# Two-layer transformer on eight cores: four PSUM banks for max tiles and three for the rest, dealt out by a written list, under a new order

## The chip, the cores and the metric

One Trainium2 chip; the kernel runs on 8 of its cores. Each core takes 4 of the 32 batches and needs nothing from the others. The metric is the device time of one execution in microseconds, that of the slowest core. The engines of a core are TensorE (PE, with its weight loads as PEld), VectorE (DVE), ScalarE (ACT), GpSimd (POOL) and SyncE (SP), whose queue issues most DMAs. PSUM, where PE writes its results, has 8 banks of 128 x 512 fp32.

## The reference

`x` is [32, 512, 256] in fp32. Two pre-norm layers of width 256 with 16 heads of 16:

```python
x = x + L0_attn(layernorm(x))   # one shared key and value head, softmax over all 512 keys
x = x + L0_ffn(layernorm(x))    # 256 x 256 in fp8 with two scales, bf16 bias
x = x + L1_attn(layernorm(x))   # 16 key and value heads, causal, ALiBi slopes
x = x + L1_ffn(layernorm(x))    # 256 x 256, W plus a low-rank product, fp32 bias

# attention, for each head
scores = q @ k.T * scale        # layer 1: + slope * (key - query), later keys -inf
out = softmax(scores) @ v       # then @ w_out.T over all heads
```

## The kernel before, in words

**Scores twice.** For each batch and layer the scores are computed two times. A *max tile* (`max`, 64 for each layer and batch; in layer 1 of 512, 384, 256 or 128 columns) is one matmul with 128 queries in the rows; DVE reads the row maximum out of its PSUM bank (L831 in layer 0; in layer 1 a masked maximum, L1669). When 16 are done, DVE splits the maxima in two bf16 parts (`split`), PE transposes them (`m`), ACT copies them out, and two DMAs put them as two more rows into `q_op`, so that the second computation subtracts the maximum by itself. An *exp tile* (`exp`, 64 and 40 for each batch) is the transposed scores, keys in the rows; ACT takes the exponential out of PSUM into `probs` (L606, L1448), and PE multiplies that with the values (`pv`). `otr`, `ont` and `out` turn the heads' output and multiply by the output weights; `xt`, `qk`, `kv`, `v` make queries, keys and values; `ft` and `ffn` are the feed-forward part.

**Splits.** fp32 operands are kept as two fp32r parts, upper and lower: `cut_x`, `split_qk`, `split_kv`, `cut_ont`, `cut_ft` are such splits (a TENSOR_SCALAR and a TENSOR_TENSOR, L724 and L726 in layer 0, L1608 and L1610 in layer 1). They run on POOL, as the normalisations (`norm1`, `norm2`, L718 and others) and the fp8 steps do; the steps in the set `ON_VECTOR` (layer, kind, k, batch) run on DVE instead. `exponent` (L871, L874) is a step of the fp8 rounding that is always DVE's.

**The order.** `ORDER` is one long written list of step names, a plus for layer 1; `joint_order` gives each name its next batch and number. Every engine goes through the same list and does what is its own, each in its own queue, so the list sets the order on every engine, and semaphores alone tie the engines together. Names such as 3.12 in this text mean batch 3, max tile 12. `warm`, `fill` and `keep` are matmuls on idle data that keep PE busy at the start and at the end.

**PSUM.** One bank holds the sums of `pv` (`ps_pv`). Max tiles go round three banks (`ps_max`), all other PE results round four (`ps_rest`), each ring in the order of the list over both layers. `joint_order` notes for each tile its bank and the tile that had it last; `wait_bank` in `tensor` lets PE wait, before the tile's first matmul, until DVE or ACT has emptied that one:

```python
    def wait_bank(pe, kind, c, k):
        earlier = banks[L, kind, c, k][1]
        if earlier:
            layer, *last = earlier
            pe.wait_ge(taken[layer][last[0]], last[1] * PER[layer][last[0]] + last[2] + 1)
```

**SP's part.** SP issues the loads of `q_op` (queries, and at L379 the rows of maxima), the loads and stores of batches, and `park` (L1153): the split weights of layer 1, made during layer 0, are put by in DRAM, since their place is needed, and `first` (L1157) fetches them again before layer 1's first `qk` (L1376).

Of the kernel before, what the change touches and what calls it, by code (L numbers as in the profile page):

```python
# [76 lines left out]
5*warm norm1 warm load_q load_k 3*warm split_kv zero warm load_x 3*warm load_q 4*warm load_q cut+ load_k load_x  # L77
load_m load_q 2*warm load_m 2*load_k load_q norm1 3*warm load_m warm load_q warm load_m warm 2*load_q load_m 2*warm
load_x raw+ clear+ weights xt 2*warm xt park+ 3*warm qk 2*warm kv qk warm lora+ warm 2*max 2*fill max 2*fill stat1
3*fill max fill 2*max 3*fill max stat1 fill max 4*fill 2*max fill stat1 2*fill max fill load_m max fill stat1 max  # L80
2*fill load_q 3*fill load_res max cut_x split_qk fill split_qk cut_x fill max weights 3*fill 2*max v fill xt max
3*fill max 2*fill max cut_x fill 2*max cut_x 2*fill max xt fill max 2*fill split max 3*fill max 2*fill split_kv fill
m fill 2*max 2*fill|fill|max|fill kv max split_qk fill max fill stat1 fill max split 2*fill|exp|fill exp fill norm1
2*max load_k exp qk 3*max|exp m max exp split_qk exp 2*max 3*exp max exp max pv exp max cut_x 2*exp 2*max pv exp max
stat1 max exp pv exp stat1 max 2*exp max exp max split pv 2*exp|max cut_x load_res max stat1 qk max exp 2*max load_m
split_qk exp pv max exp max v max m exp 2*max exp otr max 2*exp max pv 2*max|exp|max exp load_q exp max exp pv exp
2*max exp max load_m exp pv exp split 3*max exp m pv 2*exp max otr xt exp load_k max 2*exp 2*max|exp max pv
2*exp|max exp split pv 2*max|exp cut_ont m pv 2*exp|max max cut_ont xt exp split_kv exp 2*max exp max exp pv
3*exp|max pv max exp norm1 max 2*exp load_q exp max stat1 exp max pv exp max 2*exp max split exp max pv exp otr exp
stat1 max m pv 2*max 2*exp max stat1 qk stat1 load_q pv 2*max|exp max otr exp max kv exp 2*max exp ont max exp  # L90
load_m max exp max ont 2*max|exp pv max exp norm2 over 2*max|exp exp pv load_m max split exp max out stat2 m stat2
out max exp load_q max exp max stat2 exp stat2 pv 2*exp 3*max exp qk 2*max exp pv split load_m 2*exp|max exp pv exp
exponent exp 3*max exp pv load_k xt load_k otr store m 2*exp max magic max otr xt exp max v max exp max split_qk exp
pv 2*exp 3*max 2*exp pv max ft 3*exp|max pv fp8 split 2*exp|max max exp pv max m exp 2*max exp max ffn ont 2*max|exp
2*exp 2*max exp pv exp 2*max 2*exp max pv otr max 2*exp 2*max qk 2*exp 2*max load_q exp pv exp split max 2*exp max
cut_x max pv exp split_qk cut_x 2*max exp kv max exp max pv m max split_kv exp max exp otr finish exp 2*max exp pv
# [1880 lines left out]
```

## Time and profile before

| | |
|---|---|
| median of 3 runs | 525.53 us (524.92 to 525.98) |
| the profiled execution | 523.86 us |
| its span on the slowest core, core 5 | 522.0 us |
| spans of the 8 cores | 513.0 to 522.0 us |
| granted PE clock, mean, core 5 | 0.951 of full speed |
| busy, core 5 | PE 493.8, DVE 402.9, ACT 303.5, POOL 232.5 us |
| where the stages lie, core 5 | start to 71 us; layer 0 to about 288; layer 1 alone from about 330 to 500; end |

The span is from the first to the last instruction of the core, and the execution takes 1.86 us more. An engine is busy where one of its instructions runs; idle time in front of an instruction is put down to what released it. PE's weight loads run beside its matmuls, so a wait of a weight load is not yet a pause of PE. A granted clock of 1 is 2.4 GHz, of 0.5 1.2 GHz.

### The profile page before, as it was taken

The numbers are of one execution on the slowest core, as the hardware profiler recorded it, in microseconds if no ns is written. First come the engines' busy times: TensorE is split into PE (matmuls) and PEld (weight loads), VectorE is DVE, ScalarE is ACT, GpSimd is POOL, SyncE is SP. The second block draws the span as 40 slices with busy tenths as digits, with TensorE's granted clock in tenths as the row PEclk, the third lists the DMA queues.
The fourth block names the chain that finished last, engine by engine and source line by source line (L and its number), as shares of the span: only waits on it lengthen the run. The fifth ranks groups of instructions, "written<-read, shape, count | busy, mean of one in ns | idle before, by whom it ended". The sixth has DMA issues, their size and how long they took to land.

```text
span 522.0 us, 10511 instructions; the slowest of 8 cores (513.0 to 522.0 us)
## 1 busy us (share of the span) xinstructions
PE 493.8 (95%) x3558; PEld 280.4 (54%) x3558; DVE 402.9 (77%) x1120; ACT 303.5 (58%) x576; POOL 232.5 (45%) x275
## 2 busy tenths in 40 slices
PE   7797999999989998999999889999999999999988
PEld 3343444444544454354644565556676667666674
DVE  5189699898899889898576787798866868888144
ACT  1200287987668767788577343676665665566720
POOL 3278414115680345565684457410747233510433
PEclk9767699999999999899999996999999999999999
DMA  5431221463212024245779974554914554411111
GB/s 127 137 79 38 72 48 33 63 254 72 80 39 34 12 54 113 54 137 108 118 97 152 116 95 68 100 173 63 121 46 62 84 84 63 63 46 40 43 41 41
DMA packets 29965, 42.72 MB, mean 82 GB/s; under 512 B 3990, under 2 KB 18604, under 8 KB 29644
## 3 DMA queue, kind: packets, MB, share of 16 engines
q1 hardware_dynamic: 28280, 40.32, 40.7%
q10 hardware_dynamic: 1632, 1.73, 1.2%
q8 instruction: 29, 0.48, 0.5%
q14 instruction: 24, 0.20, 0.2%
HBM read 15.03 MB, written 6.95 MB: 42 GB/s over the span
## 4 chain that ended last, share of the span: by engine, by line
PE 74%; DVE 12%; POOL 4%; DMA 3%; issue 3%; ACTq 2%; ACT 1%; SPq 0%; DVEq 0%; POOLq 0%
PE ps_pv L499 9%; PE ps_rest L1313 8%; PE ps_pv L1335 8%; PE ps_rest L478 7%; PE ps_rest L1345 6%; PE ps_max L465 6%; PE ps_max L1285 6%; DVE maxima L831 5%; PE ps_rest L1376 4%; PE ps_rest L557 2%; ACTq L1429 2%; PE ps_rest L1307 2%; DMA xin<-in_x 2%; PE ps_rest L536 2%; PE ps_rest L1361 2%
## 5 line engine op out<-in xcount | busy, mean ns | idle before, releaser
L831 DVE TENSOR_REDUCE maxima<-ps_max 128x1 f32<-128x512 f32 x256 | 160.8, 682 | 16.8 <-PE ps_max L465 16.3
L606 ACT ACTIVATE probs<-ps_rest 128x512 f32<-128x512 f32 x256 | 136.1, 605 | 28.6 <-PE ps_rest L478 25.0
L1669 DVE CUSTOM_DVE_ANT_0 ps_max<-ps_max,mask 128x512 f32<-128x512 f32 (+3 forms) x256 | 120.3, 516 | 34.9 <-PE ps_max L1285 33.8
L1448 ACT ACTIVATE probs<-ps_rest 128x512 f32<-128x512 f32 x160 | 86.2, 611 | 42.2 <-PE ps_rest L1313 38.3
L465 PE MATMUL ps_max<-k_op,q_op 62*128 62x512 f32 x256 | 103.5, 487 | 7.3 <-DVE maxima L831 6.0
L478 PE MATMUL ps_rest<-q_op,k_op 64*128 64x512 f32 x256 | 92.9, 449 | 0.0
L1285 PE MATMUL ps_max<-k_heads,q_op 62*128 62x512 f32 (+3 forms) x256 | 76.3, 375 | 3.9 <-DVE maxima L1669 3.5
L1313 PE MATMUL ps_rest<-q_op,k_heads 64*128 64x512 f32 (+3 forms) x256 | 74.2, 372 | 0.0
L499 PE MATMUL ps_pv<-probs,v_op 128*32 128x512 f32 x512 | 69.4, 613 | 0.0
L465 PEld LDWEIGHTS ps_max<-k_op,q_op 62*128 62x128 f32 x256 | 45.7, 197 | 40.7 <-DVE maxima L831 29.8
L478 PEld LDWEIGHTS ps_rest<-q_op,k_op 64*128 64x128 f32 x256 | 42.3, 187 | 41.3 <-ACT probs L606 22.0
L1285 PEld LDWEIGHTS ps_max<-k_heads,q_op 62*128 62x128 f32 x256 | 41.4, 186 | 26.5 <-DVE maxima L1669 17.0
L1313 PEld LDWEIGHTS ps_rest<-q_op,k_heads 64*128 64x128 f32 x256 | 40.7, 188 | 0.0
L1669 DVE DVE_READ_ACCUMULATOR2_ANT maxima<- 128x1 f32 x256 | 36.4, 142 | 0.0
L1579 POOL TENSOR_SCALAR neg_mean<-meanvar 128x2 f32<-128x2 f32 (+1 forms) x12 | 3.1, 262 | 65.3 <-DVE meanvar L1709 56.0
L1307 PE MATMUL ps_rest<-identb,maskb 64*128 64x128 bf16 x192 | 27.1, 221 | 0.4 <-ACT probs L1448 0.4
L1376 PE MATMUL ps_rest<-xT,w_qk 128*128 128x512 f32 x96 | 27.1, 423 | 0.0
L447 PE MATMUL ps_pv<-xo 64*128 64x512 bf16 x64 | 25.7, 553 | 0.0
L1643 POOL TENSOR_SCALAR o_cols<-o_half 128x512 fp32r<-128x512 f32 x10 | 6.2, 619 | 39.3 <-issue 25.3
L1608 POOL TENSOR_SCALAR qparts<-qf 128x512 fp32r<-128x512 f32 x14 | 8.9, 633 | 32.5 <-issue 22.1
L1335 PE MATMUL ps_pv<-probs,v_first 128*32 128x512 f32 (+3 forms) x256 | 23.2, 455 | 0.0
L724 POOL TENSOR_SCALAR kparts<-kvf 32x512 fp32r<-32x512 f32 x4 | 2.4, 609 | 43.1 <-ACT kvf L664 43.1
(182 smaller groups left out, 827.9 us busy)
## 6 DMA issues: line engine op xcount, KB each, us to landing
q_op<-qparts SPq DMA_DIRECT2D x48, 128.0 KB, 3.8
q_op<-qparts SPq DMA_DIRECT2D x24, 256.0 KB, 6.4
k_heads<-qparts SPq DMA_DIRECT2D x24, 256.0 KB, 7.5
w_parts<-k_heads SPq DMA_DIRECT2D x1, 2560.0 KB, 9.9
xin<-in_x SPq DMA_DIRECT2D x4, 512.0 KB, 3.7
xres<-in_x SPq DMA_DIRECT2D x4, 512.0 KB, 4.6
x_mid<-xo SPq DMA_DIRECT2D x4, 512.0 KB, 4.6
xin<-x_mid SPq DMA_DIRECT2D x4, 512.0 KB, 4.8
```

Source lines behind the costliest of these rows:

```text
L465: pe.matmul(ps_max[:, bank("max", c, k), :], q_op[rows, cp, h % HALF, i * P:(i + 1) * P], k_op[rows, cp, :], start=True, stop=True).then_i ...
L478: pe.matmul(ps_rest[:, bank("exp", b, p), :], k_op[at:at + KB, par, T * P:(T + 1) * P], q_op[at:at + KB, par, s % HALF, :], start=True, st ...
L499: mm = pe.matmul(ps_pv[VW * j:VW * (j + 1), q0:q0 + nq], v_op[:, cp, T, 0, :], probs[:, (NT * n + T) % RING, j, 0:nq], start=(T == 0), sto ...
L606: act.activation(probs[:, n % RING, j, :], ps_rest[:, bank("exp", b, p), :], ACT.Exp).then_inc(ps_out["exp"], 1)
L831: dve.tensor_reduce(at, ps_max[:, bank("max", c, k), :], AX.X, ALU.max).then_inc(ps_out["max"], 1)
L1285: pe.matmul(ps_max[:, bank("max", c, k), 0:keys], q_op[rows, cp, h % HALF, i * P:(i + 1) * P], k_op[rows, cp, h % HALF, 0:keys], start=Tru ...
L1307: pe.matmul(blocks[:, 0:gap + 1:gap, queries], maskb[rows, half, :], identb[rows, at:at + HALF_ROWS].unsqueeze(1).to_broadcast([HALF_ROWS, ...
L1313: mm = pe.matmul(whole[:, block_at * P:block_at * P + nq], k_op[at:at + KB, par, head, T * P:(T + 1) * P], q_op[at:at + KB, par, head, q0: ...
L1335: mm = pe.matmul(ps_pv[VW * j:VW * (j + 1), q0:q0 + nq], v_op[cp][:, T, quad * QUAD + j, :], in_probs(len(GROUPS) * n + group, T, j), star ...
L1376: mm = pe.matmul(ps[:, :], w_qk[:, wp, kt, k * P:(k + 1) * P], xT[:, xp, kt, :], start=(n == 0), stop=(n == len(TERMS) - 1))
L1448: act.activation(probs[:, m % RING, row, :], ps_rest[:, bank("exp", b, p), :], ACT.Exp).then_inc(ps_out["exp"], 1)
L1669: dve.tensor_tensor_reduce(row, row, mask[:, S - keys:S], 1.0, LOWEST, ALU.add, ALU.max, at).then_inc(ps_out["max"], 1)
```

## The change

The eight banks are divided anew: four for max tiles, three for the rest, one for `pv`. The bank of each tile is no longer counted round but read from a list `BANKS`, a digit for each tile in the order of the list; for max tiles the digits still go round the four, for the rest they leave the round of three in 56 of 596 places. `ORDER` is written anew as a whole, with the same steps. 14 more steps are in `ON_VECTOR` and two fewer. The wait for the warm-up matmuls moves to max tile 0. The names and lines of the functions are otherwise the same; in the changed kernel they stand 16 lines lower.

```diff
-MAX_BANKS, REST_BANKS = 3, 4
+BANKS = """
+01201012301230123012230012301123012230102301120231210012101223001122031200112320012102312012013021022301012230102101
...
+"""
+MAX_BANKS, REST_BANKS = 4, 3
...
     banks, last = {}, {}
-    slots = {"max": 0, "rest": 0}
-    sizes = {"max": MAX_BANKS, "rest": REST_BANKS}
+    places = iter(int(digit) for digit in "".join(BANKS.split()))
     for L, c, kind, k in order:
         if kind in PER[L]:
             ring = "max" if kind == "max" else "rest"
-            n = slots[ring] % sizes[ring]
-            slots[ring] += 1
+            n = next(places)
             banks[L, kind, c, k] = n, last.get((ring, n))
             last[ring, n] = L, kind, c, k
...
-            if (c, k) == (0, MAX_BANKS - 1):
+            if (c, k) == (0, 0):
                 pe.wait_ge(parked["warmed"], parked["warm"])
...
-bias+ ft+ keep+ load_res+ 3*keep+ ft+ 2*ffn+ load_res+ store+ 2*keep+ bias+ 2*keep+|store+ store+ 14*keep+
+norm2+ keep+ load_op+ load_res+ norm2+ 2*keep+ ft+ 2*store+ keep+ load_res+ ft+ 2*ffn+ keep+ bias+ 2*store+ 2*keep+
+bias+ keep+ store+ 8*keep+ store+ 4*keep+
```

`ON_VECTOR`, the difference alone:

```diff
+    (0, "cut_ont", 0, 2), (0, "cut_ont", 0, 3), (0, "cut_ont", 1, 0), (0, "cut_ont", 1, 2),
+    (0, "cut_x", 1, 3), (0, "norm1", 0, 2), (1, "cut_x", 0, 0), (1, "norm1", 0, 3),
+    (1, "split_qk", 0, 0), (1, "split_qk", 0, 2), (1, "split_qk", 1, 0), (1, "split_qk", 2, 0),
+    (1, "split_qk", 2, 2), (1, "split_qk", 3, 2),
-    (0, "split_qk", 1, 2), (1, "cut_x", 1, 2),
```

What the new list moves is seen in the engines' own orders. First PE in layer 0, batch 3, before: L465 is a max tile, L478 an exp tile, L499 a pv tile (four matmuls), L514 an m tile. The first max row is 3.9, the next 3.10 and 3.11, the last 3.12.

```order
L499 MATMUL ps_pv<-probs,v_op 32x512 [waits exp_out_0]
L514 MATMUL ps_rest<-identb,maxima 8x128 [waits m_split_0,exp_out_0]
...
L465 MATMUL ps_max<-k_op,q_op 128x512 [waits max_out_0]
L478 MATMUL ps_rest<-q_op,k_op 128x512 [waits exp_out_0]
L465 MATMUL ps_max<-k_op,q_op 128x512 [waits max_out_0] x2
L478 MATMUL ps_rest<-q_op,k_op 128x512 [waits exp_out_0] x2
L499 MATMUL ps_pv<-probs,v_op 32x512 [waits exp_out_0]
L499 MATMUL ps_pv<-probs,v_op 32x512 x3
L465 MATMUL ps_max<-k_op,q_op 128x512 [waits max_out_0]
```

The same place of the changed kernel: the max rows are 3.8, 3.9, 3.10, 3.11 and, four at once, 3.12 to 3.15.

```order
L481 MATMUL ps_max<-k_op,q_op 128x512 [waits max_out_0]
L494 MATMUL ps_rest<-q_op,k_op 128x512 [waits exp_out_0]
L481 MATMUL ps_max<-k_op,q_op 128x512 [waits max_out_0]
L494 MATMUL ps_rest<-q_op,k_op 128x512 [waits m_out_0]
L481 MATMUL ps_max<-k_op,q_op 128x512 [waits max_out_0]
L515 MATMUL ps_pv<-probs,v_op 32x512 [waits exp_out_0]
...
L494 MATMUL ps_rest<-q_op,k_op 128x512 [waits exp_out_0] x2
L515 MATMUL ps_pv<-probs,v_op 32x512 [waits pv_copied_0,exp_out_0]
...
L494 MATMUL ps_rest<-q_op,k_op 128x512 [waits exp_out_0] x2
L494 MATMUL ps_rest<-q_op,k_op 128x512 [waits exp_out_0,m_loaded_odd_0]
L481 MATMUL ps_max<-k_op,q_op 128x512 [waits max_out_0] x4
```

Between 3.12 and the tile whose bank it takes (3.9 before, 3.8 now) stood three exp tiles and one pv tile; now eight exp tiles and two pv tiles.

On DVE at the same place, before, the exponent step (L871, L874) stands behind three maxima, of which the last is 3.8:

```order
L845 TENSOR_REDUCE maxima<-maxima 128x16
L831 TENSOR_REDUCE maxima<-ps_max 128x1 x3
L871 TENSOR_SCALAR magic_0<-z_0 128x1024
L874 TENSOR_SCALAR magic_0<-magic_0 128x1024
L831 TENSOR_REDUCE maxima<-ps_max 128x1 x6
```

In the changed kernel it stands behind five, of which the last is 3.7:

```order
L905 RECIPROCAL recip<-ps_rest 128x16
L910 TENSOR_TENSOR o_rows<-ps_rest,recip 128x4x64
L847 TENSOR_REDUCE maxima<-ps_max 128x1 x5
L887 TENSOR_SCALAR magic_0<-z_0 128x1024
L890 TENSOR_SCALAR magic_0<-magic_0 128x1024
```

So the step comes one maximum earlier in the row of batch 3's maxima.

Last PE at the change of layers, before: L1285 is a max tile of layer 1 (1.0, tiles 43 to 46: 128, 512, 384 and 256 columns), L1307 and L1313 an exp tile, L1356 an m tile, L1345 a values projection.

```order
L1285 MATMUL ps_max<-k_heads,q_op 128x128 [waits max_out_1]
L1285 MATMUL ps_max<-k_heads,q_op 128x512 [waits max_out_1]
L1307 MATMUL ps_rest<-identb,maskb 128x2x64 [waits qk_out_1]
...
L1313 MATMUL ps_rest<-q_op,k_heads 128x256 x2
L1356 MATMUL ps_rest<-identb,maxima 8x128 [waits m_split_1,exp_out_1]
L1356 MATMUL ps_rest<-identb,maxima 8x128 x3
L1285 MATMUL ps_max<-k_heads,q_op 128x384 [waits max_out_1]
L1285 MATMUL ps_max<-k_heads,q_op 128x256 [waits max_out_1]
L1345 MATMUL ps_rest<-w_v,xT 128x256 [waits x_cut_1_1,x_cut_0_1,exp_out_1]
```

The same tiles of the changed kernel, from 46 (256 columns) over 47 (128); L1351 is a pv tile and L1392 a qk block.

```order
L1301 MATMUL ps_max<-k_heads,q_op 128x256 [waits max_out_1]
L1372 MATMUL ps_rest<-identb,maxima 8x128 [waits m_split_1,exp_out_1]
L1372 MATMUL ps_rest<-identb,maxima 8x128 x3
L1351 MATMUL ps_pv<-probs,v_first 32x512 [waits pv_copied_0,v_out_1,exp_out_1]
L1351 MATMUL ps_pv<-probs,v_first 32x512 x3
L1301 MATMUL ps_max<-k_heads,q_op 128x128 [waits max_out_1]
L1392 MATMUL ps_rest<-xT,w_qk 128x512 [waits x_cut_1_1,x_cut_0_1,exp_out_1]
L1392 MATMUL ps_rest<-xT,w_qk 128x512 x5
L1351 MATMUL ps_pv<-probs,v_first 32x384 [waits exp_out_1]
```

Tile 46 had the bank of 43 and has that of 42; an m tile, a pv tile, a qk block and another pv tile now stand between it and tile 48. On SP's queue `park` (L1153, in the changed kernel L1169) moves from behind the first load of maxima of batch 1 to between the first and the second load of maxima of batch 3; the fetch stands right behind that second load.

## Rows read from the trace of the kernel before

**Rows 1.** Page, engine totals: busy us, share of the span, instructions.
```profile
PE 493.8 (95%) x3558; PEld 280.4 (54%) x3558; DVE 402.9 (77%) x1120; ACT 303.5 (58%) x576; POOL 232.5 (45%) x275
```

**Rows 2.** Windows by stage: start, end, length, busy us of each engine, clock, DMA.
```profile
71.00:288.00 217.00, 211.12 (x1387) 100.93 (x1390) 186.70 (x397) 163.88 (x315) 103.76 (x117) 0.98 0.42 89
288.00:330.00 42.00, 37.84 (x247) 25.32 (x239) 33.05 (x108) 18.08 (x33) 23.85 (x28) 0.88 0.78 98
330.00:500.00 170.00, 168.43 (x1589) 112.61 (x1588) 124.92 (x502) 105.49 (x200) 61.92 (x84) 1.00 0.41 73
```

**Rows 3.** What PE waits for: us in total, times, longest.
```profile
PE ps_max L465 <- DVE maxima L831: 6.0, 9, 2.0
PE ps_max L1285 <- DVE maxima L1669: 3.5, 5, 2.3
...
PE ps_rest L1304 <- DMA q_op<-mrows: 1.5, 1, 1.5
```

**Rows 4.** Timeline of PE: start, us, instruction, in brackets idle time before and releaser.
```profile
154.08 0.50 PE L465 MATMUL ps_max<-k_op,q_op 62*128 62x512 f32 x1 [1.51 <-DVE maxima L831]
...
208.36 0.49 PE L465 MATMUL ps_max<-k_op,q_op 62*128 62x512 f32 x1 [1.95 <-DVE maxima L831]
...
311.91 0.58 PE L1285 MATMUL ps_max<-k_heads,q_op 62*128 62x256 f32 x1 [2.32 <-DVE maxima L1669]
```

**Rows 5.** Timeline of DVE, ahead of those three.
```profile
150.92 2.50 DVE L726 TENSOR_TENSOR qparts<-qf,qparts 128x512 fp32r<-128x512 f32 x1
...
206.07 1.64 DVE L874 TENSOR_SCALAR magic<-magic 128x1024 f32<-128x1024 f32 x1
...
308.83 2.76 DVE L718 TENSOR_SCALAR xn<-x,neg_mean,rstd 128x256 bf16<-128x256 f32 x4 [0.44 <-POOL rstd L708]
```

**Rows 6.** Windows behind the three pauses, columns as in rows 2.
```profile
154.50:158.00 3.50, 3.50 (x23) 1.79 (x22) 2.98 (x6) 2.42 (x4) 2.62 (x3) 0.51 0.93 157
209.40:212.80 3.40, 3.40 (x15) 1.03 (x13) 2.82 (x6) 2.10 (x5) 3.18 (x2) 0.54 0.65 147
311.60:321.80 10.20, 9.89 (x33) 6.02 (x33) 9.87 (x24) 1.72 (x4) 7.73 (x9) 0.50 0.57 77
```

**Rows 7.** Idle before weight loads and matmuls: L478, then L465, then L1285.
```profile
  ACT probs L606: 22.0, 34
...
  DVE maxima L831: 35.8, 63
...
  DVE maxima L1669: 20.5, 38
```

**Rows 8.** Page, groups: exp tiles' matmuls; busy, mean ns, idle before.
```profile
L478 PE MATMUL ps_rest<-q_op,k_op 64*128 64x512 f32 x256 | 92.9, 449 | 0.0
```

**Rows 9.** Groups of DVE by line: busy, mean ns, idle before.
```profile
L1610 DVE TENSOR_TENSOR qparts<-qf,qparts 128x512 fp32r<-128x512 f32 x2 | 1.4, 692 | 0.1
L1608 DVE TENSOR_SCALAR qparts<-qf 128x512 fp32r<-128x512 f32 x2 | 0.8, 425 | 1.3 <-issue 1.3
L718 DVE TENSOR_SCALAR xin<-xin,neg_mean,rstd 128x256 f32<-128x256 f32 x4 | 1.4, 410 | 1.9 <-POOL rstd L708 1.9
```

**Rows 10.** Timeline of SP's queue: the park, and batch 3's first load of maxima.
```profile
106.17 0.49 SPq L1153 DMA_DIRECT2D w_parts<-k_heads  x1
...
222.04 1.33 SPq L379 DMA_DIRECT2D q_op<-mrows  x2
```

**Rows 11.** DMA issues from 100 to 250 us: KB, median us to landing.
```profile
w_parts<-k_heads SPq DMA_DIRECT2D x1, 2560.0 KB, 9.9
...
w_v<-w_parts SPq DMA_DIRECT2D x1, 512.0 KB, 9.1
```

**Rows 12.** Timeline of PE: layer 1's first qk block, and the last matmuls.
```profile
247.40 1.65 PE L1376 MATMUL ps_rest<-xT,w_qk 128*128 128x512 f32 x6
...
517.67 4.06 PE L1255 MATMUL ps_pv<-mask,identb 128*128 128x512 bf16 x18
```

**Rows 13.** Timeline of POOL beside the first of rows 5.
```profile
150.63 2.24 POOL L779 TENSOR_TENSOR xq<-xq,xn 128x1024 bf16<-128x1024 bf16 x1
```

More of the change, by code:

```diff
@@ L76 @@
 ORDER = """
[L77 to L96, printed above, removed]
@@ L102 @@
-max pv finish 2*exp|max ffn load_m otr 2*exp|max max exp pv exp max ont xt+ split 2*max 2*exp m max exp cut_ont exp
-2*max exp pv exp load_q split_qk+ 2*max xt+ otr exp 2*max exp max exp ffn exp max pv ont exp max first+ max load_m
-exp split exp max pv max 2*exp 2*max|exp exp pv 3*exp|max pv exp 2*max m out max exp 2*max exp qk+ 2*exp 2*max
-stat1+ stat2 exp stat2 aux+ max exp out split_qk+ qk+ norm2 exp max stat1+ 2*exp over exp magic 2*pv stat2 store v+
-stat2 split_qk+ exp otr qk+ exponent qk+ 3*exp stat1+ v+ m split pv exp load_m exp fp8 2*exp pv 2*exp stat1+ exp
@@ new lines @@
+exp max store m norm2 load_m split_qk pv exp 2*max exp otr 2*max exp load_x+ max exp max pv max exp ffn ont exp
+split 2*max|exp|max exp max 3*exp 2*max exp max 2*pv m over exp max 2*out max exp 2*max exp stat2 max exp v stat2
+exp max exp stat2 exp pv exp max 2*exp max pv split stat2 2*max otr qk 2*exp 2*max|exp|max 2*exp max load_q exp
+exponent pv m 3*exp|max pv stat1+ split_qk exp max 2*exp pv 3*exp 4*max 2*exp max pv max exp max stat1+ exp pv split
+otr 2*max stat1+ 2*exp max ft m exp stat1+ max pv exp magic max 2*exp 2*max pv max 2*exp max fp8 2*max exp max exp
@@ new lines @@
+pv max+ exp max+ ft 2*exp ffn pv finish 3*max+|exp norm2 over ffn 3*max+|exp exp magic max+ pv exp norm1+ 2*max+
+2*exp|max+ split+ pv max+ otr split_qk+ xt+ max+ exp max+ m+ pv max+ exp 2*max+ send+ otr xt+ 2*pv finish 4*max+ ont
+otr max+ cut_ont load_q 3*max+ ont qk+ split_qk+ max+ exp+ max+ load_m exp+ finish exp+ out stat1+ max+ park+ qk+
+stat2 exp+ stat2 2*max+ load_m exp+ max+ out 2*stat1+ exp+ stat2 max+ cut_x+ max+ exp+ cut_x+ cut_ont qk+ stat2 exp+
+split+ stat1+ max+ split_qk+ max+ exp+ max+ v+ max+ norm2 max+ exp+ max+ first+ exponent max+ m+ pv+ max+ magic
@@ new lines @@
+cut_ft+ max+ ft+ split_qk+ max+ split+ pv+ exp+ 2*max+ exp+ max+ m+ pv+ 2*max+ exp+ load_op+ ft+ ffn+ store exp+
+2*max+ exp+ max+ send+ qk+ 2*max+ exp+ max+ bias+ 2*max+|exp+ max+ otr+ pv+ split_qk+ split+ 2*max+|exp+ max+ pv+
+exp+ 3*max+ exp+ 2*pv+ exp+ 2*max+ 2*exp+ 3*max+ exp+ m+ pv+ max+ exp+ 2*max+ otr+ ffn+ 2*max+ send+ max+ exp+
+cut_ft+ ont+ otr+ exp+ 2*max+ exp+ max+ pv+ 2*max+ exp+ split+ ont+ 3*exp+ 4*max+ 2*exp+ max+ pv+ m+ max+ exp+ max+
+bias+ qk+ send+ max+ exp+ qk+ out+ 2*max+ exp+ 2*max+ stat2+ out+ v+ exp+ split+ split_qk+ 2*max+ 2*exp+ 2*max+
@@ new lines @@
+store pv+ max+ exp+ 2*max+ exp+ 2*pv+ send+ 2*max+|exp+ exp+ load_x+ exp+ 3*max+ cut_ont+ ont+ exp+ 2*max+ exp+ pv+
+late+ out+ otr+ exp+ max+ exp+ stat2+ exp+ max+ 4*exp+ m+ send+ stat2+ 2*pv+ split+ exp+ load_res+ cut_ft+ exp+ ft+
+out+ cut_ft+ otr+ 2*exp+ 2*pv+ 2*exp+ stat2+ exp+ pv+ 4*exp+ cut_ont+ 2*exp+ cut_ont+ ft+ stat2+ pv+ norm2+ 2*pv+
+otr+ bias+ ffn+ otr+ ffn+ ont+ norm2+ ont+ cut_ft+ keep+ out+ stat2+ load_op+ stat2+ keep+ cut_ft+ load_op+ out+
+2*stat2+ 2*keep+ 2*cut_ft+ keep+ load_op+ 2*keep+ bias+ keep+ 2*load_op+ keep+ 2*store+ load_res+ keep+ 2*load_op+
```

95 lines of the change are left out of this document (56 added, 39 removed).

## The prediction, made before the changed kernel ran

> **What bounds the kernel now.** I read the engine totals first. TensorE (PE) is busy for 493.8 of 522.0 us [rows 1]; so an end that comes earlier must come out of PE's pauses, its slow-clock stretches or its own work. The change leaves PE's instructions as they are (3558 before and after). Then the windows by stage [rows 2]: in layer 0's steady part, 71 to 288 us, PE is busy 211.12 of 217 us at a granted clock of 0.98, and VectorE (DVE) 186.70; at the change of layers, 288 to 330 us, PE 37.84 of 42 at 0.88; after that 168.43 of 170 at 1.00. Little can be had from the last part, something from the first two.
>
> The list of what PE waits for [rows 3] then says which pauses a bank decides: 6.0 us in 9 waits of layer 0's max tiles and 3.5 us in 5 of layer 1's, together 9.5 us, each until DVE has read the maximum out of an earlier tile's bank. Three of the 14 are long [rows 4]: 1.51 us before 154.08, 1.95 before 208.36, 2.32 before 311.91, together 5.78. What DVE did instead of maxima is in its timeline [rows 5]: the lower part of a query split for 2.50 us, the second half of the exponent step for 1.64, a normalisation in four passes for 2.76. Behind each pause the granted clock is about half, 1.2 instead of 2.4 GHz: 0.51 over 3.5 us, 0.54 over 3.4 and 0.50 over 10.2 [rows 6].
>
> The profiled execution took 523.9 us, 1.7 less than the median 525.5 of the runs; the sum is made against it and 1.7 added at the end. A measurement of this kernel tells a difference of about 0.2%, 1.05 us.
>
> **The change, part by part.**
>
> *The fourth max bank.* A max tile waits for the tile four before it, not three. The long pauses by the new order: at the first, the DVE step ahead of it (query split, k=1 of batch 2) goes back to GpSimd (POOL). At the second, the exponent step now stands on DVE after maximum 7 of batch 3, and tile 12, which takes the bank of tile 8, has eight exp tiles and two pv tiles between that one and itself; before, tile 12 took the bank of tile 9, with three exp tiles and one pv tile between them. At the third, tile 46 of layer 1's batch 0 waited for maximum 43, which stood behind the normalisation; now it needs 42, and two pv tiles and a six-matmul qk block stand before tile 48. I take all three away: -5.8. Of the other 11 waits, 3.7 us together, I take half, -1.8, because the new order puts max tiles closer in places (four in a row at once). Max waits: -7.6, bounds 0 and -9.5.
>
> The Trainium skill, "TensorE: Matmul & The Clock Gate", section "HAM oscillation — how this bites in real kernels", tells of a matmul kernel at 126.6 us to which PSUM double-buffering gave no further gain (125.5 us). If that held here, neither the bank won nor the bank lost would count and of my sum only -1.2 would be left, 524.3 us by the median. The pauses of [rows 4], each ended by the release of a bank, speak against it here; that outcome is part of rival C.
>
> *The clock.* With the first two pauses their slow stretches should go: 3.5 x 0.49 = 1.7 and 3.4 x 0.46 = 1.6. The third is worth 10.2 x 0.50 = 5.1 at most, but DVE is busy for 9.87 of those 10.20 us [rows 6] and feeds PE there, so a full clock would mostly wait for it: between 0 and 5.1 I take 2.0, nearer to nothing. Clock: -5.3, bounds 0 and -8.4.
>
> *The lost rest bank.* Exp, m, otr, ont, out, xt, qk, v, ft and ffn tiles share three banks instead of four. I counted in both orders how often a rest bank is used again with no long PE block (pv, a projection) between its two uses and at most four score tiles: 40 of 592 before, 136 after; of max banks 67 of 509 before, 15 after. So the tightness moves from one ring to the other. The nearest row for a tight reuse is the weight load of layer 0's exp tiles, which waited for ScalarE (ACT) 34 times, 22.0 us, 0.65 each, while the matmuls behind it show no idle time of PE at all [rows 7, 8]: PE still had earlier matmuls to run. 96 more reuses x 0.65 = 62 us of such waits. From below, by that row, they cost PE nothing. From above, by the max tiles, whose weight loads waited 35.8 + 20.5 = 56.3 us [rows 7] for 9.5 us of PE idle [rows 3], a share of 0.17: 10.6 us. A reader of a rest bank is mostly ACT, whose next work is short (exp, 0.6 us), unlike DVE's, whose long steps made the pauses; so I take less than the middle, +4.0.
>
> *A new pause.* An order laid down anew will have one place that it does not foresee, as the old one had three: 1.5 us, the shortest of [rows 4], and 1.7 of clock: +3.2. From below it is nothing.
>
> *Steps lent to DVE.* 14 steps move from POOL to DVE, 2 go back: net ten splits of 0.43 + 0.69 us and two normalisations of four passes of 0.41 [rows 9], 11.2 + 3.3 = 14.5 us of DVE work. In layer 0 (net four splits, one normalisation) that is 6.1 us against 217 - 186.70 = 30.3 free; the rest falls into the change of layers and the part after it, where DVE is free too. What covers it is PE's queue of rest work; if the cover is gone, DVE delays maxima as in [rows 5], which is rival E. 0.
>
> *Layer 1's first exp tile.* It waited 1.5 us for the rows of maxima to arrive [rows 3]; the new order puts about 1 us more PE work between the m tile and it: -0.8, bounds 0 and -1.5.
>
> *The park.* The store of 2.56 MB of layer 1's weights moves on SP's queue from 106.17 us to just behind the first maxima load of batch 3, issued at 222.04, ahead of the second, and lands 9.9 us later, about 232; the fetch behind it needs up to 9.1, 241; the first qk block of layer 1 starts at 247.40 [rows 10 to 12]. The fetch waits for the park at the head of SP's queue, and behind it stand the store of batch 2 and the third maxima load, which come later anyway. Slack some 6 us, so 0; if the row loads get in its way, up to 1.5 us at one exp tile, as in [rows 3].
>
> *The tail.* The span ends with the keep-busy matmuls, 18 after the last ffn tile, in 4.06 us [rows 12]; now 16: 2 x 0.23 = -0.4. The warm-up wait that moves from max tile 2 to tile 0 lies in the start, where max tiles wait for operands: 0.
>
> Sum: -7.6 - 5.3 + 4.0 + 3.2 - 0.8 - 0.4 = -6.9. Profiled 517.0, median **518.6**.
>
> **The rivals.** *A, the forecast*, 518.6.
> *B, deeper gain.* No new pause (-3.2), rest banks free (-4.0), the third slow stretch fully back (-3.1): -17.2, 508.3. For it: the exp rows show no idle before their matmuls [rows 8]. Against: DVE at 9.87 of 10.20 in that stretch [rows 6].
> *C, the wait changes rings.* Rest tiles stop PE for the whole 10.6 and one clock fall only goes: -7.6 + 10.6 - 1.7 - 0.8 - 0.4 = +0.1, 525.6. For it: tight reuses move from 67 to 15 in one ring and from 40 to 136 in the other. Against: ACT is quicker free than DVE.
> *D, slower: rest tiles wait in bursts.* With three banks a run of exp tiles fills them all while ACT copies a pv or projection tile; PE then stands still long enough for the clock to fall. Price: 10.6 for the waits, and three new slow stretches of 1.7 with the three old ones kept: -7.6 - 0.8 - 0.4 + 10.6 + 5.1 = +6.9, 532.4. It decides where PE's idle before rest tiles passes 8.8 us, or 3.7 if those three falls come too.
> *E, slower: the lent steps.* A split's lower part on DVE took 2.50 us at 150.92, beside a POOL step of 2.24 that began just before [rows 5, 13], against 0.69 [rows 9]. The net splits add such parts; if three of them meet POOL so, each costs what that one did, 1.51 + 1.7: 9.6. -7.6 - 0.8 - 0.4 + 4.0 + 9.6 = +4.8, 530.3. The Trainium skill, "SBUF — State Buffer", section "Who interferes with whom", has it that a DVE instruction with two SBUF inputs and a GpSimd one that reads SBUF lock each other out of a shared port pair for a whole instruction; the 2.50 us agree. Against E: the change takes just this step off DVE.
> That the change does not do what it says is excluded by the order: every max tile waits for the fourth before it.
>
> **How the numbers follow.** A 0.45, B 0.15, C 0.15, D 0.17, E 0.08. Faster by over 0.2% are A and B: 0.60; same C: 0.15; slower D and E: 0.25. A's own range, with the rest term from 0 to 10.6 and the pause in or out, is 511 to 525. The range for 8 in 10 leaves out half of B and a good half of D: 509.5 to 531.0.
>
> **What would show it.** Right: PE's waits for maxima under 3 us with none over 1 us near batch 3's tile 12 and layer 1's tile 46; granted clock 1.00 over the two short stretches; in the 288 to 330 stage a clock above 0.92; before rest tiles 2 to 6 us of PE idle that were 0.0. Wrong: idle before exp tiles near 10 us (C, D), DVE lower parts over 2 us beside POOL with a max wait behind them (E), or a qk block that waits for the fetched weights (the park).

## The result and the profile after

The changed kernel takes 542.2 us (median of 4 runs, 541.5 to 543.7) against 525.7 of the kernel before in the same session: ratio 1.0328, 95% interval 1.0303 to 1.0352, 16.5 us slower. Forecast were 518.6 and a range up to 531.0, with 0.25 on slower. Some executions of a kernel run in a slower state, in which the cores of a die show a lower clock and take up to 9% longer; medians and ratios below are over the others, so that the 535.5 and 9.3 us of later expectations are 535.4 and 9.2 here. The profiled execution took 541.47 us, its span on core 4 is 539.6 us. The page gives PE and its clock; the groups under it are layer 0's max and exp matmuls, line, operation, count, busy, mean ns, idle time before:

```profile
PE 502.1 (93%) x3558; PEld 284.0 (53%) x3558; DVE 414.3 (77%) x1148; ACT 306.2 (57%) x576; POOL 211.8 (39%) x247
...
PEclk9755999999999999999999997769999999999999
...
L481 PE MATMUL ps_max<-k_op,q_op 62*128 62x512 f32 x256 | 99.0, 471 | 5.3 <-DVE maxima L847 3.9
L494 PE MATMUL ps_rest<-q_op,k_op 64*128 64x512 f32 x256 | 100.5, 458 | 1.7 <-ACT probs L622 0.7
```

PE is busy 8.3 us longer than in [rows 1], with the same 3558 matmuls, and idle for 37.5 us of the span instead of 28.2. The busy time of the exp tiles has grown from the 92.9 us of [rows 8] to 100.5 with their mean time hardly changed (449 and 458 ns): they overlap less.

What PE waits for, us in total, times, longest (compare [rows 3]):

```profile
PE ps_max L481 <- DVE maxima L847: 3.9, 5, 1.7
PE ps_rest L579 <- DVE xq L795: 2.8, 2, 1.8
...
PE ps_rest L1385 <- POOL xin L1610: 2.1, 1, 2.1
...
PE ps_rest L1320 <- ACT probs L1464: 1.3, 2, 1.1
...
PE ps_rest L1361 <- ACT probs L1464: 0.9, 2, 0.5
...
PE ps_rest L1320 <- DMA q_op<-mrows: 0.5, 1, 0.5
...
PE ps_max L1301 <- DVE maxima L1685: 0.3, 1, 0.3
```

The max waits have shrunk from 9.5 us to 4.2, the wait for the rows of maxima from 1.5 to 0.5. New are waits for an operand, 1.8 and 2.1 us long, and many small ones for `probs`: tiles of the rest ring whose bank ACT has not emptied. Windows of the changed kernel (columns as in [rows 2]):

```profile
71.00:296.00 225.00, 216.68 (x1370) 103.05 (x1362) 192.46 (x405) 163.57 (x311) 90.54 (x100) 0.99 0.39 83
...
318.00:329.00 11.00, 8.48 (x76) 5.22 (x73) 10.67 (x24) 5.32 (x11) 9.69 (x8) 1.00 0.67 89
329.00:345.00 16.00, 13.83 (x88) 8.40 (x85) 7.46 (x33) 7.53 (x12) 8.63 (x11) 0.57 0.56 84
345.00:362.00 17.00, 15.79 (x98) 9.85 (x102) 10.76 (x41) 9.03 (x17) 1.90 (x2) 0.70 0.42 134
```

Layer 0 keeps its clock now (0.99 as a whole, the two stretches of [rows 6] are gone; one of 3.4 us at 281.7 is new), but at the change of layers 33 us run at 0.57 and 0.70, a loss of 16 x 0.43 + 17 x 0.30 = 12.0 us of clock, against 10.2 x 0.50 = 5.1 at the third pause before. The timeline of PE there shows how it begins:

```profile
328.27 0.61 PE L579 MATMUL ps_rest<-identb,xq 128*128 128x128 bf16 x8 [1.77 <-DVE xq L795]
...
331.51 1.08 PE L1385 MATMUL ps_rest<-ident,xin 128*128 128x128 f32 x4 [2.08 <-POOL xin L1610]
...
348.74 0.20 PE L1320 MATMUL ps_rest<-identb,maskb 64*128 64x64 bf16 x1 [1.13 <-ACT probs L1464]
```

PE comes to `ft` of layer 0's last batch and to an `xt` of layer 1 before DVE and POOL have made their operands, then, at 348.74, to an exp tile whose bank is still full.

### The profile page after: what moved, and what is told of

The parts are those of the page before. It is cut to its first block and busy times, and to the rows that moved or that the text cites. A ratio compares the mean times of both kernels' runs of the same rounds, so it can differ in the third digit from the quotient of the medians.

```text
span 539.6 us, 10512 instructions; the slowest of 8 cores (530.8 to 539.6 us)
## 1 busy us (share of the span) xinstructions
PE 502.1 (93%) x3558; PEld 284.0 (53%) x3558; DVE 414.3 (77%) x1148; ACT 306.2 (57%) x576; POOL 211.8 (39%) x247
## 5 line engine op out<-in xcount | busy, mean ns | idle before, releaser
L481 PE MATMUL ps_max<-k_op,q_op 62*128 62x512 f32 x256 | 99.0, 471 | 5.3 <-DVE maxima L847 3.9
L494 PE MATMUL ps_rest<-q_op,k_op 64*128 64x512 f32 x256 | 100.5, 458 | 1.7 <-ACT probs L622 0.7
L1329 PE MATMUL ps_rest<-q_op,k_heads 64*128 64x512 f32 (+3 forms) x256 | 78.9, 387 | 0.0
L481 PEld LDWEIGHTS ps_max<-k_op,q_op 62*128 62x128 f32 x256 | 44.3, 194 | 28.7 <-DVE maxima L847 21.2
L1301 PEld LDWEIGHTS ps_max<-k_heads,q_op 62*128 62x128 f32 x256 | 43.0, 195 | 24.3 <-issue 11.0
L1329 PEld LDWEIGHTS ps_rest<-q_op,k_heads 64*128 64x128 f32 x256 | 43.1, 199 | 0.0
L1323 PE MATMUL ps_rest<-identb,maskb 64*128 64x128 bf16 x192 | 28.3, 229 | 0.9 <-ACT probs L1464 0.8
L1392 PE MATMUL ps_rest<-xT,w_qk 128*128 128x512 f32 x96 | 27.4, 424 | 0.6 <-ACT probs L1464 0.5
L719 POOL TENSOR_SCALAR neg_mean<-meanvar 128x4 f32<-128x4 f32 x8 | 1.6, 197 | 58.9 <-DVE meanvar L879 42.4
L463 PE MATMUL ps_pv<-xo 64*128 64x512 bf16 x64 | 23.8, 525 | 0.0
L1351 PE MATMUL ps_pv<-probs,v_first 128*32 128x512 f32 (+3 forms) x256 | 23.0, 459 | 0.0
L1351 PE MATMUL ps_pv<-probs,v_op 128*32 128x512 f32 (+3 forms) x256 | 21.2, 439 | 0.0
```

What stands on the lines that cost most here:

```text
L481: pe.matmul(ps_max[:, bank("max", c, k), :], q_op[rows, cp, h % HALF, i * P:(i + 1) * P], k_op[rows, cp, :], start=True, stop=True).then_i ...
L494: pe.matmul(ps_rest[:, bank("exp", b, p), :], k_op[at:at + KB, par, T * P:(T + 1) * P], q_op[at:at + KB, par, s % HALF, :], start=True, st ...
L1301: pe.matmul(ps_max[:, bank("max", c, k), 0:keys], q_op[rows, cp, h % HALF, i * P:(i + 1) * P], k_op[rows, cp, h % HALF, 0:keys], start=Tru ...
L1323: pe.matmul(blocks[:, 0:gap + 1:gap, queries], maskb[rows, half, :], identb[rows, at:at + HALF_ROWS].unsqueeze(1).to_broadcast([HALF_ROWS, ...
L1329: mm = pe.matmul(whole[:, block_at * P:block_at * P + nq], k_op[at:at + KB, par, head, T * P:(T + 1) * P], q_op[at:at + KB, par, head, q0: ...
L1351: mm = pe.matmul(ps_pv[VW * j:VW * (j + 1), q0:q0 + nq], v_op[cp][:, T, quad * QUAD + j, :], in_probs(len(GROUPS) * n + group, T, j), star ...
```

## The experiments

All times are medians; ratios are against the kernel before in the same session (524 to 526 us), with 95% intervals. Between kernels of different sessions the ratios are the surer comparison; where the medians say something else, both are given. "Old" is the order and the `ON_VECTOR` of the kernel before, "new" those of the change.

**The banks without the order, the order without the banks.** Four kernels that differ in the rings alone, each counted round except where the list gives the bank:

```diff
-MAX_BANKS, REST_BANKS = 3, 4
+MAX_BANKS, REST_BANKS = 4, 3
```

and likewise 3, 3 in the old order, 3, 4 and 3, 3 in the new.

old_order_4_3: 

> The old order with the banks of the change, 4 for max tiles and 3 for the rest, each ring counted round. Theory R (the lost rest bank costs what PE lost): PE waits for rest banks as in the changed kernel, some 10 us more than before, and the max waits of 9.5 us shrink to under 4: 528 to 540 us. Theory O (the new order is what costs, by steps that PE reaches before their operands): the division alone is no loss, the three long max pauses go: 514 to 524 us.

old_order_3_3: 

> The old order with one rest bank taken away and nothing given for it (3 and 3, one bank idle). Theory R: 532 to 545 us, and the distance to the old order with 4 and 3 is the worth of the fourth max bank there, 4 to 10 us. Theory O: the rest bank is worth little, 525 to 529 us.

new_order_3_4: 

> The new order and the new steps on DVE, with the old division, 3 max and 4 rest banks, counted round. Theory R: rest waits fall from some 13 us to under 4, max waits come back by some 10, so 532 to 542 us, no slower than the changed kernel; Theory O: the operand waits at the change of layers and the slow clock behind them stay, and the max bank that the order was laid for is missing: 543 to 552 us.

new_order_3_3: 

> The new order with three max banks and its three rest banks by the list, one bank idle: what the fourth max bank is worth in the new order. If that order puts max tiles closer because it has four: 548 to 560 us. If the fourth bank is worth only what the old waits were (9.5 us of PE idle): 545 to 551. If it is worth nothing there: 541 to 544.

| banks (max, rest) | old order | new order |
|---|---|---|
| 3, 4 | 526.2 | 578.5 (1.1006, 1.0964 to 1.1047) |
| 4, 3 | 535.4 (1.0173, 1.0142 to 1.0204) | 542.2, the change |
| 3, 3 | 539.8 (1.0251, 1.0190 to 1.0312) | 587.7 (1.1162, 1.1102 to 1.1222) |

In the old order the fourth rest bank is worth 13.6 us (539.8 - 526.2; by the interval 10.0 to 16.4) and a fourth max bank 4.4 (539.8 - 535.4; the two intervals leave some 0.5 to 8): the division alone is 9.2 us slower. In time that is theory R. The new order under the same banks is 6.8 us slower still (542.2 - 535.4), which R does not explain. And in the new order the fourth max bank is worth 45.5 us (587.7 - 542.2), five times the waits of [rows 3]: no expectation had this, nor the 578.5. This order was laid for four max banks, and it is no order for three.

Where the rest ring costs is seen in the old order. First the engine totals with 3 and 3 banks, where only the rest bank is gone; then, with 4 and 3, the group of exp tiles and what their weight loads and matmuls waited for:

```profile
PE 510.2 (95%) x3558; PEld 284.0 (53%) x3558; DVE 403.9 (75%) x1120; ACT 305.4 (57%) x576; POOL 232.3 (43%) x275
```
```profile
L478 PE MATMUL ps_rest<-q_op,k_op 64*128 64x512 f32 x256 | 101.5, 458 | 5.0 <-ACT probs L606 2.9
```
```profile
  ACT probs L606: 41.5, 80
```

With 3 and 3 banks PE is busy 16.4 us longer than in [rows 1], and idle for 27.9 of 538.1 us where it was 28.2 of 522.0. With 4 and 3, 34 waits for ACT in [rows 7] have become 80, 22.0 us have become 41.5, and the exp tiles' busy time has grown by 8.6 us over [rows 8] while PE's idle time before them is 5.0. So what the rest bank costs is mostly not idle time: an exp tile that is held up runs later, more often with no max tile beside it. Added up from the starts and ends in the traces (slowest cores), layer 0's exp tiles run with no max tile beside them for 17.8 us in the kernel before, 27.8 with 3 and 3 banks, 28.6 with 4 and 3, and 27.4 in the changed kernel. A timeline of PE of the kernel before shows the pairs, one of each kind every 0.23 us:

```profile
127.90 0.39 PE L465 MATMUL ps_max<-k_op,q_op 62*128 62x512 f32 x1
127.90 0.62 PE L478 MATMUL ps_rest<-q_op,k_op 64*128 64x512 f32 x2
128.13 0.39 PE L465 MATMUL ps_max<-k_op,q_op 62*128 62x512 f32 x1
```

and one of the changed kernel shows exp tiles at ACT's pace, the second and the fourth of the four with no max tile beside them; ACT's own row stands behind it:

```profile
206.21 0.49 PE L494 MATMUL ps_rest<-q_op,k_op 64*128 64x512 f32 x1
206.29 0.41 PE L481 MATMUL ps_max<-k_op,q_op 62*128 62x512 f32 x1
206.70 0.98 PE L494 MATMUL ps_rest<-q_op,k_op 64*128 64x512 f32 x2
207.19 0.49 PE L481 MATMUL ps_max<-k_op,q_op 62*128 62x512 f32 x1
207.68 0.49 PE L494 MATMUL ps_rest<-q_op,k_op 64*128 64x512 f32 x1
```
```profile
205.56 3.53 ACT L622 ACTIVATE probs<-ps_rest 128x512 f32<-128x512 f32 x7
```

ACT takes seven exp tiles back to back in 3.53 us, 0.50 each, and PE's exp tiles follow at 0.49.

**Is the bank held by ACT's reading?** Half of each exponential is left out, except in the first four groups of layer 0 (layer 1's line is cut to half in the same way):

```diff
-            act.activation(probs[:, n % RING, j, :], ps_rest[:, bank("exp", b, p), :],
+            cols = S if n < RING else S // 2
+            act.activation(probs[:, n % RING, j, 0:cols], ps_rest[:, bank("exp", b, p), 0:cols],
```

old_4_3_half_exp: 

> Leaves work out: after the first four groups ScalarE takes the exponential of half of each exp tile's columns only, so each exp bank is free some 0.25 us sooner. The old order with 4 and 3 banks was 9.3 us slower than with 3 and 4. Theory A (a rest bank is held for as long as ScalarE reads it, three of them pace PE by ScalarE's rate): with half reads that distance, to the same edit under 3 and 4 banks, goes to between -6 (the worth of the fourth max bank) and +2 us. Theory S (the hold is the way there and back, semaphores and starts, that a shorter read does not change): it stays at 7 to 11 us.

old_3_4_half_exp: 

> The same edit (half of each exp tile's columns left out after the first four groups) with the old banks, the pair's other half. Rest waits were 2.3 us there, so the edit should give little by itself: 520 to 526 us by both theories; under 515 would mean that ScalarE paced PE with four banks too.

new_half_exp: 

> Leaves work out as the other half-exp kernels do (ScalarE takes half of each exp tile's columns after the first four groups), in the changed kernel. If its rest waits (13 us) are exp banks held by ScalarE as in the old order: 528 to 534 us, 9 to 13 less, and what stays over the old banks with the same edit (522.4) is the order's own loss, some 7 to 10. If the new order's placing of the banks had already dealt with them: 537 to 541.

With four max and three rest banks 523.7 us (0.9997, 0.9982 to 1.0012), with three and four 522.4 (0.9964, 0.9943 to 0.9986): the distance of 9.2 us is down to 1.3. By the ratios the same edit gives 9.2 us under three rest banks and 1.9 under four. With four and three banks the page has ACT's exponential at 0.40 us instead of 0.60, and exp tiles' weight loads and matmuls waited 51 times for it instead of 80:

```profile
L607 ACT ACTIVATE probs<-ps_rest 128x256 f32<-128x256 f32 (+1 forms) x256 | 89.0, 396 | 52.6 <-PE ps_rest L478 47.5
```
```profile
  ACT probs L607: 30.4, 51
```

That bears out theory A: a rest bank is held for as long as ACT reads it. The edit also brings forward whatever ACT does behind an exponential, and how much of the gain that is no run here parts. In the new order the edit gives 6.9 us (535.4; 1.0199, 1.0163 to 1.0236), less than the 9 to 13 expected; its places off the round, or its order, may already have dealt with a part, which no run here tells. 535.4 is still 13.0 over the old order and banks with the same edit, more than the 7 to 10 expected.

**The change of layers.** Four steps moved later in the new list:

```diff
+MOVES = [((0, 3, 'ft', 0), (1, 0, 'max', 55)), ((1, 2, 'xt', 0), (1, 0, 'max', 60)), ((0, 3, 'ffn', 0), (1, 0, 'exp', 17)), ((1, 0, 'm', 2), (1, 0, 'max', 57))]
+    for what, behind in MOVES:
+        order.remove(what)
+        order.insert(order.index(behind) + 1, what)
```

new_moved_transition: 

> The changed kernel with four steps moved later in the list at the change of layers (ft and ffn of layer 0's last batch, an xt and an m of layer 1), so that PE comes to them when their operands are there. Theory O (these two operand waits, 1.8 and 2.1 us, start the slow clock that follows): 531 to 537 us, the long slow stretch at 329 to 343 gone, and with it the order's whole distance to the old order under the same banks (535.5). If the slow clock comes from something else: 538 to 541.

538.3 us (1.0276, 1.0260 to 1.0292), 3.9 less than the change by the medians and 2.7 by the ratios: at the edge of the 538 to 541 for a slow clock that comes from something else, and above theory O's 531 to 537. The slow stretch did not go; in its profile PE waits 1.65 us at 327.00 for a maximum instead, since DVE was on the fp8 steps:

```profile
327.00 0.96 PE L1311 MATMUL ps_max<-k_heads,q_op 62*128 62x384 f32 x3 [1.65 <-DVE maxima L1695]
```

**The three long pauses of the kernel before**, taken on in four ways in the old order with the old banks:

```diff
+MOVES = [((0, 2, 'max', 13), (0, 1, 'exp', 48)), ((0, 2, 'max', 14), (0, 2, 'max', 13)), ((0, 3, 'max', 12), (0, 2, 'exp', 45)), ((0, 3, 'max', 13), (0, 3, 'max', 12)), ((1, 0, 'max', 46), (1, 0, 'pv', 0))]
...
+MOVES = [((1, 1, 'v', 1), (1, 0, 'max', 45)), ((1, 0, 'pv', 0), (1, 1, 'v', 1))]
...
+ON_VECTOR = (ON_VECTOR - set([(0, 'split_qk', 1, 2)])) | set([])
...
+ON_VECTOR = (ON_VECTOR - set([(0, 'split_qk', 1, 2), (0, 'norm2', 0, 3)])) | set([])
```

in this order the kernels old_moved_pauses, old_v_pv_first, old_split_to_pool and old_split_norm_to_pool (a move names the step and the one behind which it now stands).

old_moved_pauses: 

> The kernel before, its banks as they were, with five max tiles moved by a few places at its three long pauses, so that PE has exp, ft, v or pv work in front of the tile that waits. If the pauses and the clock that falls behind them are worth what the prediction put on them (5.8 and some 5 us), less about 3 us for score tiles that run alone: 514 to 521 us. If PE only waits elsewhere for the same DVE work: 523 to 528.

old_v_pv_first: 

> The kernel before, with a values block and a pv tile of PE put in front of max tile 46 of layer 1's batch 0 and nothing moved on DVE: the third pause of 2.32 us is filled with 2.6 us of PE work. If the pause starts the slow clock: -4 to -7 us. If the stretch is bound by DVE either way: -1 to +1.

old_split_to_pool: 

> The kernel before, with one step less on DVE: the query split of batch 2, k=1, whose lower part took 2.50 us at 150.92 and stood before the first long pause, goes back to GpSimd. If a long pause and the slow clock behind it are caused by that one DVE step: 1.5 + 1.7 us less than the kernel before, -2 to -4 us. If PE meets the same shortage of maxima at the next tiles, as the moved max tiles showed at this place: within 1 us of the kernel before.

old_split_norm_to_pool: 

> As the kernel with the split back on GpSimd, and also layer 0's second normalisation of batch 3 (2.76 us on DVE before the third pause) back on GpSimd. Cause by the single step: 2.3 us of pause and up to 5 of slow clock on top, -5 to -10 us against the kernel before. DVE as the bound of the whole stretch (9.87 of 10.20 us busy): another -1 to -3 for the 2.76 us of DVE work alone. GpSimd too late with it (the fp8 step waits): 0 or slower.

534.0 us (1.0192, 1.0165 to 1.0218), 529.7 (1.0073, 1.0049 to 1.0096), 524.4 (0.9992, 0.9962 to 1.0022) and 533.2 (1.0137, 1.0104 to 1.0170). None gave what the pauses were priced at, and the expectation that a single step causes a pause and its slow clock fell each time. The first two were slower than any number expected of them; of the other two the split alone came out level and both steps together slower, as the expectations that PE meets the same shortage, or POOL is too late, had it. PE's timelines show where the pauses went. With the max tiles moved the first two are shorter, 0.45 and 0.19 instead of 1.51, 1.10 instead of 1.95, and a third, in front of which DVE's own order moved too, is longer:

```profile
152.07 0.61 PE L568 MATMUL ps_rest<-identb,xq 128*128 128x128 bf16 x8 [0.45 <-ACT probs L611]
...
155.02 0.46 PE L470 MATMUL ps_max<-k_op,q_op 62*128 62x512 f32 x1 [0.19 <-DVE maxima L836]
...
207.87 1.69 PE L470 MATMUL ps_max<-k_op,q_op 62*128 62x512 f32 x3 [1.10 <-DVE maxima L836]
...
316.90 0.68 PE L1290 MATMUL ps_max<-k_heads,q_op 62*128 62x384 f32 x1 [4.50 <-DVE maxima L1674]
```

and yet the clock falls behind the first two (windows of that kernel):

```profile
155.40:158.80 3.40, 3.40 (x15) 1.03 (x14) 2.28 (x7) 0.78 (x3) 0.86 (x1) 0.50 1.12 125
209.00:213.00 4.00, 3.94 (x19) 1.79 (x19) 2.88 (x7) 1.88 (x4) 3.76 (x3) 0.63 0.59 101
```

With the split on POOL, POOL's fp8 step comes later, and PE waits at the same place for `ft`'s operand instead of a maximum:

```profile
154.76 1.01 PE L565 MATMUL ps_rest<-identb,xq 128*128 128x128 bf16 x8 [1.75 <-POOL xq L781]
```

With the normalisation on POOL too, and with the v block and pv tile put first, the third pause is back a few max tiles further on, longer than the 2.32 us of [rows 4]; a row of each:

```profile
318.66 0.68 PE L1287 MATMUL ps_max<-k_heads,q_op 62*128 62x384 f32 x1 [4.10 <-DVE maxima L1671]
```
```profile
315.51 0.68 PE L1290 MATMUL ps_max<-k_heads,q_op 62*128 62x384 f32 x1 [2.58 <-DVE maxima L1674]
```

**Lent steps.** Four more of layer 1's query splits on DVE, in the old order:

```diff
+ON_VECTOR = (ON_VECTOR - set([])) | set([(1, 'split_qk', 0, 2), (1, 'split_qk', 1, 0), (1, 'split_qk', 2, 0), (1, 'split_qk', 2, 2)])
```

The splits are those of batch 0, k=1 and 2, and of batch 2, k=0 and 2; the expectation names them loosely.

old_lent_four: 

> The kernel before with four of the 14 steps lent to DVE (query splits of layer 1: batch 0 k=0 and 2, batch 2 k=0 and 1 among them), banks and order as they were: 4.5 us more of DVE work. The prediction put nothing on it: -1 to +1 us. If lent steps delay maxima or meet GpSimd at a shared port: +2 to +8 us.

537.0 us (1.0215, 1.0176 to 1.0255): a loss, and larger than the second theory had it. The mean granted clock of its slowest core is 0.940, where it was 0.951. DVE's timeline has one likely reason:

```profile
260.65 0.66 DVE L1610 TENSOR_SCALAR qparts<-qf 128x512 fp32r<-128x512 f32 x1 [3.79 <-ACT qf L1514]
261.34 1.51 DVE L1612 TENSOR_TENSOR qparts<-qf,qparts 128x512 fp32r<-128x512 f32 x1
```

The split stands at the head of DVE's queue 3.79 us before its operand is there, and whatever comes behind it waits. In the changed kernel a step that takes longer than it did is a split's upper part, 1.78 us instead of the 0.43 of [rows 9], beside a POOL step of 2.38 us that began at 273.10:

```profile
273.99 1.78 DVE L1624 TENSOR_SCALAR qparts<-qf 128x512 fp32r<-128x512 f32 x1
```

Giving the change's lent steps back to POOL was not tried.

**Idle matmuls in the pauses.** The waits stay, PE works on; the idle matmuls go into a rest bank that is free and filled next (the table of the kernel before; that of the change has 8 ahead of its `ft` at 328.27 and 9 ahead of its `xt` at 331.51):

```diff
+IDLE = {(0, 'max', 2, 13): (('ft', 0, 0), 6), (0, 'max', 3, 12): (('exp', 2, 43), 8), (1, 'max', 0, 46): (('v', 1, 1), 10)}
...
+            (kind2, c2, k2), n = IDLE[L, kind, c, k]
+            wait_bank(pe, kind2, c2, k2)
+            for _ in range(n):
+                pe.matmul(ps_rest[:, bank(kind2, c2, k2), :], identb[:, :], mask[:, :], start=True, stop=True,
+                          skip_group_check=True)
```

old_idle_work: 

> The kernel before with 6, 8 and 10 idle matmuls in its three long pauses, written into banks that are free there and filled next. The waits stay (5.8 us), the slow stretches behind them (17.1 us at half clock) go if standing still causes them: 517 to 523 us, and then it beats both kernels. If the stretches come from the work behind the pauses: 525 to 528.

new_idle_work: 

> The changed kernel with 8 and 9 idle matmuls (128 x 128 by 512, bf16) in the two operand waits at the change of layers, written into the bank that the waiting tile fills afterwards. If the slow clock behind the waits is the larger part and comes from PE standing still: 532 to 537 us, the slow stretch at 329 to 343 gone. If the clock falls for the sparse work behind the waits all the same: 541 to 544.

new_half_exp_idle_work: 

> Leaves work out as the half-exp kernels do, and has the 17 idle matmuls at the change of layers, in the changed kernel. If the two losses are separate: 542.2 - 6.9 - 4.9 = 530.4, between 529 and 532. If with the banks free sooner the same waits come at other tiles, so that the idle matmuls miss them: 533 to 536.

old_idle_work_four: 

> The kernel before with idle matmuls in its three long pauses and six more ahead of layer 1's first exp tile, which waited 1.3 to 2.2 us for its rows of maxima. If that wait lets the clock fall on the slow cores (it did on one core of the run with three): 519 to 522 us, 0 to 2 less than with three. If not: 521.5 to 523.5, no difference.

In the old order 522.4 us (0.9956, 0.9931 to 0.9981): faster than both kernels. The pause at the third place, in PE's timeline, and the windows behind all three:

```profile
311.29 2.11 PE L1144 MATMUL ps_rest<-mask,identb 128*128 128x512 bf16 x9 [0.16 <-issue]
313.60 0.38 PE L1308 MATMUL ps_max<-k_heads,q_op 62*128 62x256 f32 x1 [0.21 <-DVE maxima L1693]
```
```profile
155.00:159.00 4.00, 4.00 (x30) 1.51 (x28) 3.96 (x9) 3.62 (x7) 2.12 (x3) 1.00 1.00 143
209.00:213.00 4.00, 4.00 (x29) 1.53 (x29) 4.00 (x9) 3.62 (x8) 3.67 (x4) 1.00 0.43 60
313.00:323.00 10.00, 9.06 (x66) 5.21 (x64) 9.72 (x24) 3.96 (x9) 7.25 (x9) 1.00 0.54 76
```

All three run at full clock, where [rows 6] had 0.51, 0.54 and 0.50: 8.4 us of clock in these places. The time gained is 2.3 us by the ratio. Two causes for so little are in the trace, and no run parts them. DVE is busy for 9.72 of the last 10 us, so a faster PE may only wait for it. And on core 4, the slowest here, three other stretches are slow that were not on the slowest core before, 5.0 us of clock:

```profile
270.30:273.70 3.40, 3.40 (x21) 1.27 (x18) 0.96 (x5) 1.38 (x3) 2.05 (x4) 0.51 1.10 117
297.70:301.10 3.40, 3.40 (x13) 2.77 (x12) 1.36 (x5) 0.01 (x1) 0.00 (x0) 0.51 1.07 106
325.00:328.40 3.40, 3.40 (x22) 2.48 (x22) 1.40 (x6) 2.05 (x5) 2.68 (x3) 0.50 0.25 64
```

The middle one stands behind layer 1's first exp tile. Six more idle matmuls in front of that tile took it away (293 to 305 us at 1.00 on all eight cores) and the time stayed (522.7; 0.9939, 0.9915 to 0.9963); stretches near 270 and 325 are still there on some cores (core 0: 0.86 over 265 to 277, 0.83 over 320 to 330).

In the new order 537.3 us (1.0227, 1.0193 to 1.0261), 4.9 less by the medians and 5.3 by the ratios, the window of 329 to 345 at full clock:

```profile
329.00:345.00 16.00, 14.45 (x127) 8.27 (x126) 10.45 (x45) 9.66 (x17) 10.75 (x13) 1.00 0.60 88
345.00:352.00 7.00, 6.97 (x40) 5.39 (x41) 4.90 (x20) 3.92 (x8) 0.00 (x0) 0.67 0.57 212
```

Both edits together: 530.6 us (1.0122, 1.0074 to 1.0170), where 530.4 was expected if the two losses are separate. The median agrees; the interval, 529.6 to 534.6, reaches into the 533 to 536 of the other expectation, so it is likely and not shown.

## Why the prediction was wrong

*The lost rest bank* is the step that failed: "PE still had earlier matmuls to run", so that a wait of an exp tile's weight load costs PE little; +4.0, bounds 0 and 10.6. One rest bank less measured +13.6 in the old order (10.0 to 16.4), more than three times the term and above its upper bound. Both bounds priced PE's idle time. The loss lies mostly in exp tiles that no longer run beside max tiles, which the profile books as busy time (92.9 to 101.5 us, [rows 8] and the page of the old order with 4 and 3; PE's idle time with 3 and 3 is 27.9 us after 28.2), and in short waits (2.9 us in 10 for layer 0's exp tiles, none over 0.5). The reason given for a low value, that ACT's work is short (0.6 us), was the wrong way round: the half-exp kernels show that this reading time is what three banks do not cover.

*The max waits and the clock*, -7.6 and -5.3: the waits went as said where they were named (tile 3.12 and tile 46 no longer wait, 9.5 us became 4.2, both slow stretches in layer 0 went). But the worth of the fourth max bank, waits and clock in one, was 4.4 us in the old order beside the forecast 12.9. What the runs show of it: a pause that is filled or whose DVE step is taken away comes back at a later tile or for another operand (the four kernels on the pauses), and with 8.4 us of clock given back at the three pauses, while 5.0 were lost in other places of the slowest core, the gain was 2.3 us (old_idle_work). The sentence on [rows 6], that a full clock would mostly wait for DVE, fits this and is not shown by it; a slow stretch that goes in one place and comes in another the sum did not have.

The sentence of the Trainium skill, "TensorE: Matmul & The Clock Gate", section "HAM oscillation — how this bites in real kernels", by which PSUM double-buffering gave its kernel no further gain, does not carry over: here a fourth max bank gave 4.4 us in one order and 45.5 in the other, and a fourth rest bank 13.6.

*The new pause*, +3.2: there is one, of two waits, at a place that had not been named, the change of layers. The clock behind it alone gave 4.9 us back (new_idle_work) where 1.7 was put on it; the waits, 1.8 and 2.1 us, stayed in that kernel and have no price of their own. The term is of the right kind and too small.

*The lent steps*, 0: in the changed kernel the lower parts of layer 1's query splits on DVE (8, six of them lent) took 0.76 us on average and one upper part 1.78; their price there was not measured alone. Rival E's sign is not there: no lower part on DVE took over 2 us (the longest 1.65). The four lent under the old order cost 2.15%, some 11 us, so under that order the cover of which the prediction spoke was not there. *The rows of maxima* (-0.8; 1.5 became 0.5 us), *the park* (0; no wait of a `qk` block for the fetch in the list of waits) and *the tail* (-0.4; the last matmuls take 3.63 us for 16) went as forecast.

In sum: in the old order the division of the banks makes 9.2 of the 16.5 us, 13.6 lost and 4.4 won. The new order under these banks makes 6.8, and 4.9 of them go when PE's clock stays up behind two early steps at the change of layers; 2 us are left. These shares hold along this path alone: with half of each exponential left out the division costs 1.3 us and the new order 11.7 (535.4 - 523.7), of which 6.9 are left with the idle matmuls as well (530.6 - 523.7). What the new order costs beside its slow stretch, 2 us or 7, was not taken apart and stays open. Of the rivals D came nearest, a ring of three that exp tiles fill, but with a wrong price: it counted on slow stretches behind the rest waits, and the old order with 4 and 3 banks lost its 9.2 us at a mean granted clock of 0.965 on its slowest core, where the kernel before had 0.951.
